# Transposing the second half of x1 on VectorE and through memory, in a post-norm transformer block on eight cores

**Profile.** The page is one execution under the profiler, slowest core; times in us unless marked ns, Lnnn a source line. Parts: engine busy times, 40 slices in busy tenths (PEclk is TensorE's granted clock), DMA queues, the critical chain, the costliest instruction groups (busy, mean ns, idle before and its releaser), DMA issues.

```text
span 100.9 us, 1609 instructions; the slowest of 8 cores (99.7 to 100.9 us)
## 1 busy us (share of the span) xinstructions
PE 95.1 (94%) x547; PEld 83.5 (83%) x547; DVE 77.3 (77%) x167; ACT 60.9 (60%) x103; POOL 34.6 (34%) x68
## 2 busy tenths in 40 slices
PE   5999989999999999999999999999999999999930
PEld 5789978888888888888888888887888988899920
DVE  1019288896999999998959979779979778685770
ACT  5026549999993999679500426348998466852030
POOL 0000100100285433454901845962391251304250
PEclk9999999999999999999999999999999999999995
DMA  2979999920000000000000000000000001100123
GB/s 31 252 164 355 316 331 237 318 110 0 0 3 0 0 0 3 6 0 0 0 0 0 0 0 10 0 0 0 0 0 0 0 0 67 44 3 31 73 104 104
DMA packets 2456, 6.46 MB, mean 64 GB/s; under 512 B 272, under 2 KB 784, under 8 KB 2192
## 3 DMA queue, kind: packets, MB, share of 16 engines
q1 hardware_dynamic: 2448, 6.36, 21.2%
HBM read 5.31 MB, written 1.05 MB: 63 GB/s over the span
## 4 chain that ended last, share of the span: by engine, by line
PE 80%; DMA 8%; DVE 2%; SPq 2%; issue 2%; ACT 1%; POOL 1%; POOLq 1%; ACTq 0%; DVEq 0%
PE psum L222 56%; PE psum L373 13%; DMA p_f<-in_x_t 8%; PE psum L372 6%; PE psum L369 2%; PE psum L395 2%; DVE g_lo L676 1%; PE psum L370 1%; SPq L193 1%; SPq L196 1%; ACT g_hi L510 1%; POOLq L42 1%; POOL rstd L898 1%; DVE stats L747 0%; DVE x L739 0%
## 5 line engine op out<-in xcount | busy, mean ns | idle before, releaser
L373 PE MATMUL psum<-v_hl,p_hi 128*128 128x512 f32 x56 | 20.0, 395 | 0.0
L532 ACT ACTIVATE x<-x,shift,rstd 128x256 f32<-128x256 f32 x11 | 6.6, 600 | 19.2 <-POOL shift L902 19.0
L372 PE MATMUL psum<-v_hl,p_lo 128*128 128x256 f32 x56 | 15.7, 280 | 0.0
L222 PE MATMUL psum<-xt_hi,g_lo 128*128 128x512 f32 x32 | 12.7, 396 | 0.3 <-DVE g_lo L676 0.3
L549 ACT ACTIVATE p_f<-psum,column 128x512 f32<-128x512 f32 x16 | 10.7, 687 | 3.3 <-PE psum L222 3.3
L222 PE MATMUL psum<-xt_hi,g_hi 128*128 128x512 f32 x32 | 12.5, 391 | 0.0
L222 PE MATMUL psum<-xt_lo,g_hi 128*128 128x512 f32 x32 | 12.5, 390 | 0.0
L373 PEld LDWEIGHTS psum<-v_hl,p_hi 128*128 128x128 f32 x56 | 10.5, 188 | 2.1
L720 DVE TENSOR_TENSOR p_lo<-p_f,p_hi 128x1024 fp32r<-128x1024 f32 x8 | 11.4, 1431 | 0.5 <-ACT p_hi L522 0.5
L898 POOL TENSOR_TENSOR rstd<-mean_var,neg_half 128x1 f32<-128x1 f32 x16 | 9.9, 617 | 3.7 <-DVE mean_var L751 3.7
L372 PEld LDWEIGHTS psum<-v_hl,p_lo 128*128 128x128 f32 x56 | 10.5, 188 | 0.4
(11 more groups left out here) (106 smaller groups left out, 223.3 us busy)
## 6 DMA issues: line engine op xcount, KB each, us to landing
tern_raw<-in_w_t SPq DMA_DIRECT2D x2, 1024.0 KB, 12.2
x<-in_x SPq DMA_DIRECT2D x2, 512.0 KB, 14.8
out<-x SPq DMA_DIRECT2D x3, 256.0 KB, 2.4
wqk<-in_w_qk SPq DMA_DIRECT2D x2, 257.0 KB, 3.5
p_f<-in_x_t SPq DMA_DIRECT2D x2, 256.0 KB, 5.5
p_f<-in_x_t SPq DMA_DIRECT2D x1, 512.0 KB, 8.2
wv_raw<-in_w_v SPq DMA_DIRECT2D x1, 256.0 KB, 6.7
out<-x SPq DMA_DIRECT2D x2, 128.0 KB, 1.9
```

What stands on the lines that cost most here:

```text
L222: last = nc.tensor.matmul(dst, lhs, rhs, start=start and n == 0, stop=stop and n == len(terms) - 1)
L372: nc.tensor.matmul(*low, start=False, stop=False)
L373: last = nc.tensor.matmul(*high, start=False, stop=j == TILES - 1)
L532: nc.scalar.activation(x1[:, i, :], x1[:, i, :], ACT.Identity, bias=shift[:, k:k + 1], scale=rstd[:, k:k + 1]).then_inc(normed_act, 1)
```

**Old kernel.**

| | us |
|---|---|
| time, median of 2 runs (103.19 to 103.83) | 103.51 |
| profiled execution's own time | 102.67 |
| its span, on the slowest core (all cores 99.7 to 100.9) | 100.9 |
| TensorE matmuls busy | 95.1 (94%) |
| VectorE busy | 77.3 (77%) |
| ScalarE busy | 60.9 (60%) |
| GpSimd busy | 34.6 (34%) |

**Task.**

```python
# x: 8 x 1024 x 256, float32; D = 256, FF = 1024
qkv = einsum('bsd,fd->bsf', x, W) + b
q, k, v = split(qkv, 3, axis=-1)
attn = softmax(einsum('bik,bjk->bij', q, k) / 256, axis=1)   # over i
x1 = layernorm(x + einsum('bij,bjk->bik', attn, v))
h = gelu(einsum('bsd,fd->bsf', x1, ternary(W1)) + b1)        # 1024 wide
out = layernorm(x1 + einsum('bsf,df->bsd', h, ternary(W2)) + b2)
```

**Change tried.** The second half of x1 is no longer transposed by TensorE. VectorE transposes it in blocks of 32 by 32 (`t_blocks`, one instruction for each of the four tiles), one transfer writes the 512 KB to a buffer in memory, and four transfers of 128 KB read it back with the blocks moved to their partitions. ScalarE and VectorE then make the high and low parts from SBUF and not from PSUM, with an access pattern that puts the tokens in order. The order of work on TensorE, ScalarE and VectorE is changed as well: output tiles 0, 1 and 2 are started early and split into two parts of four chunks, and so are tiles 3, 4 and 5. GpSimd's addition of b2 to the second half waits for the block transposes. `xt_lo` shares its memory with later buffers.

```diff
+        blocks = sb("blocks", [P, QS, DC, TPH, Q])
+        x1t_raw = sb("x1t_raw", [P, QS, DC, TPH, Q])
...
+        def t_ready(engine, half, c):
+            if half == 0:
+                engine.wait_ge(t_psum, c + 1)
+            else:
+                engine.wait_ge(x1t_moved, 16 * QS)
+
+        def t_raw(half, c):
+            return x1t_raw[:, :, c, :, :].rearrange("p a i q -> p i a q") if half else ps_t[:, c, :]
+
+        def t_parts(x1t, half, c):
+            return x1t[:, half, c, :].rearrange("p (i a q) -> p i a q", i=TPH, a=QS) if half else x1t[:, half, c, :]
...
+            sp.wait_ge(blocks_set, TPH)
+            sp.dma_start(moved, blocks[:].rearrange("p r c i q -> p (r c i q)")).then_inc(blocks_kept, 16)
+            sp.wait_ge(blocks_kept, 16)
+            moved_rows = moved.rearrange("(a d) (r f) -> d r a f", a=QS, r=QS)
+            for r in range(QS):
+                rows = slice(r * Q, (r + 1) * Q)
+                sp.dma_start(x1t_raw[rows].rearrange("d a c i q -> d a (c i q)"),
+                             moved_rows[:, r, :, :]).then_inc(x1t_moved, 16)
...
-            def transpose_half(half):
-                wait_normed(pe, TPH * (half + 1))
-                if half:
-                    pe.wait_ge(t_lo_set, DC)
-                else:
-                    pe.wait_ge(cols_loaded, 16)
-                    pe.wait_ge(exp_done, TILES)
+            def transpose_first():
+                wait_normed(pe, TPH)
+                pe.wait_ge(cols_loaded, 16)
+                pe.wait_ge(exp_done, TILES)
                 for c in range(DC):
                     for i in range(TPH):
-                        last = nc.tensor.transpose(ps_t[:, c, i * P:(i + 1) * P],
-                                                   x1[:, half * TPH + i, c * P:(c + 1) * P], identity)
+                        last = nc.tensor.transpose(ps_t[:, c, i * P:(i + 1) * P], x1[:, i, c * P:(c + 1) * P], identity)
                     last.then_inc(t_psum, 1)
...
-            mix_part(6, range(3)); transpose_half(0); mix_part(6, range(3, TILES))
+            mix_part(6, range(3)); transpose_first(); mix_part(6, range(3, TILES))
             mix_part(7, range(4)); ups([0]); mix_part(7, range(4, TILES)); ups([1, 2, 3, 4, 5])
-            transpose_half(1)
-            ups([6, 7]); down_part(0, range(5))
-            ups([8, 9, 10]); down_part(0, range(5, FC))
-            down(1)
-            ups([11, 12]); down(2)
-            ups([13, 14, 15]); down(3)
+            down_part(0, range(4))
+            ups([6])
+            down_part(1, range(4))
+            ups([7])
+            down_part(2, range(4))
+            for t in range(3):
+                down_part(t, range(4, FC))
+            ups([8, 9, 10, 11]); down_part(3, range(4))
+            ups([12]); down_part(3, range(4, FC))
+            ups([13]); down_part(4, range(4))
+            ups([14]); down_part(5, range(4))
+            ups([15])
+            down_part(4, range(4, FC))
+            down_part(5, range(4, FC))
             begin_last()
-            down(4)
-            down(5)
             down(6)
...
-                    act.wait_ge(t_psum, DC * half + c + 1)
-                    nc.scalar.activation(x1t_hi[:, half, c, :], ps_t[:, c, :], ACT.Copy).then_inc(t_hi_set, 1)
+                    t_ready(act, half, c)
+                    nc.scalar.activation(t_parts(x1t_hi, half, c), t_raw(half, c), ACT.Copy).then_inc(t_hi_set, 1)
...
-            gelus([1, 2, 3, 4])
+            gelus([1, 2, 3, 4, 5, 6, 7])
             t_high(1)
-            gelus([5, 6, 7])
-            gelus([8, 9, 10])
+            gelus([8])
             normalise(8)
+            gelus([9, 10])
+            normalise(9)
             gelus([11, 12])
-            normalise(9)
+            normalise(10)
             gelus([13, 14, 15])
-            normalise(10)
             seed_last()
             normalise(11)
...
+            def t_blocks(i):
+                wait_normed(dve, TPH + i + 1)
+                nc.vector.transpose(blocks[:, :, :, i, :],
+                                    x1[:, TPH + i, :].rearrange("p (c r d) -> p r c d", c=DC, r=QS)).then_inc(blocks_set, 1)
+
             def t_low(half):
                 for c in range(DC):
                     dve.wait_ge(t_hi_set, DC * half + c + 1)
-                    nc.vector.tensor_tensor(x1t_lo[:, half, c, :], ps_t[:, c, :], x1t_hi[:, half, c, :].bitcast(F32),
+                    nc.vector.tensor_tensor(t_parts(x1t_lo, half, c), t_raw(half, c), t_parts(x1t_hi, half, c).bitcast(F32),
...
             t_low(0)
             residuals([6])
+            residuals([7])
+            t_blocks(0)
+            t_blocks(1)
+            t_blocks(2)
             h_halves([0])
-            residuals([7])
-            h_halves([1])
             normalise(7)
-            h_halves([2, 3, 4])
+            t_blocks(3)
+            h_halves([1, 2, 3, 4, 5, 6, 7])
             t_low(1)
-            h_halves([5, 6, 7])
-            h_halves([8])
             residuals([8])
-            h_halves([9, 10])
             residuals([9])
-            h_halves([11, 12])
+            h_halves([8, 9])
             residuals([10])
+            h_halves([10, 11, 12])
+            residuals([11])
             h_halves([13, 14, 15])
-            residuals([11])
             residuals([12])
...
-                pool.wait_ge(t_psum, DC * (half + 1))
-                if half == 0:
+                if half:
+                    pool.wait_ge(blocks_set, TPH)
+                else:
+                    pool.wait_ge(t_psum, DC)
```

More of the change, by code:

```diff
@@ L19, with postln_block_kernel @@
 W1, W2 = 0, 1
-def postln_block_kernel(nc, x, x_t, w_qk, w_v, v_rows, cols, w1_t, w2_t, out):
+def postln_block_kernel(nc, x, x_t, w_qk, w_v, v_rows, cols, w1_t, w2_t, moved, out):
     S, D = x.shape
@@ L71, in postln_block_kernel @@
         CONSTS = 7
-        xt_hi, xt_lo = sb("xt_hi", [P, DC, S], F32R), sb("xt_lo", [P, DC, S], F32R)
+        xt_hi = sb("xt_hi", [P, DC, S], F32R)
         g_hi, g_lo = sb("g_hi", [P, DC, S], F32R), sb("g_lo", [P, DC, S], F32R)
@@ L92, in xt_raw @@
             return p_f[:].rearrange("p h n -> p (h n)")[:, DC * a:DC * b].rearrange("p (c n) -> p c n", c=DC)
+        Q = 32
+        QS = P // Q
         h_f = p_f[:].rearrange("p a (c n) -> p (a c) n", n=HALF)
@@ L98, in postln_block_kernel, with sb_early @@
         with ExitStack() as early:
-            def sb_early(name, shape):
-                return early.enter_context(nc.sbuf_tensor(name, shape, F32))
+            def sb_early(name, shape, dt=F32):
+                return early.enter_context(nc.sbuf_tensor(name, shape, dt))
             abs_w = sb_early("abs_w", [P, 2, D * FF // P])
@@ L105, in postln_block_kernel @@
             v_f = sb_early("v_f", [P, TILES, DV])
+            xt_lo = sb_early("xt_lo", [P, DC, S], F32R)
         wq, bq_bk, wk = wqk[:, :, 0:D], wqk[:, :, D:D + 2], wqk[:, :, D + 2:]
@@ L170, in postln_block_kernel @@
         t_psum, t_hi_set, t_lo_set = sem("t_psum"), sem("t_hi_set"), sem("t_lo_set")
+        blocks_set, blocks_kept, x1t_moved = sem("blocks_set"), sem("blocks_kept"), sem("x1t_moved")
         h_psum, gelu_done = sem("h_psum"), sem("gelu_done")
@@ L981 @@
     out = nc.dram_tensor("out_0", (S, D), _mybir.dt.from_np(x.dtype), kind="ExternalOutput").ap()
-    postln_block_kernel(nc, *args, out)
+    moved = nc.dram_tensor("moved", (P, S * D // 2 // P), _mybir.dt.from_np(x.dtype)).ap()
+    postln_block_kernel(nc, *args, moved, out)
     r = run(nc, in_maps, core_ids=list(range(CORES)))
```

**Estimate beforehand.** TensorE was taken to bound the stretch, running without a gap. From 103.5 us, less 0.9 for the transposes, plus 2.3 for the first wait and 1.7 for the last, came 106.6 us; range 104.5 to 109.5.

**After the run.** Change in run time: +8.7%.

The changed kernel takes 111.67 us (median of 11 runs) against 102.83 us for the kernel before (10 runs): a ratio of 1.0867, 95% interval 1.0834 to 1.09, so 8.9 us slower. Some executions are longer, by up to 12 us, with a lower granted clock on some cores: medians are of all executions, ratios and intervals leave those out. The forecast was 106.6 us with a range of 104.5 to 109.5; it started from 103.5 us, so it forecast 3.1 us of slowdown.

What follows compares the result with a forecast made beforehand.

Steps and rivals of the forecast that it cites:

- the first wait: TensorE at h chunks 1 to 3, after up 5: waits for VectorE's copies and subtractions, ending about 74.6 us; 2.3 us lost.
- The saving of 0.87 us: TensorE's eight transposes of the second half, 71.35 to 72.22 us: removing them saves 0.87 us if nothing else makes TensorE wait.
- The last wait: At the kernel's end, last subtraction 2.4 us after last up product, only three chunks (0.7 us) covering: 1.7 us more lost.
- The path by memory: Store 3.3, loads 3.7, copy and subtraction 2 us, from 71.2 to 80.2; barely hidden, as up 8 comes at about 81.1.

**Why the prediction was wrong.**

The direction was right and the size was not: 106.6 us forecast, 111.7 measured; in slowdown, 3.1 us against 8.9, as the kernel before measured 102.8 us and not the 103.5 that the sum started from. The main cause of the slowdown is that TensorE, which had worked without a gap, is made to ask for chunks of h that VectorE has not finished. On core 1 it stands for 4.3 us at chunks 1 to 3 of output tile 0, loses 2.7 us at the lower clock right after, and stands 1.2 us at chunks 6 and 7 and 1.7 us at the last chunks of tile 4. That is 9.9 us against 0.87 saved, and the kernel was 8.9 us slower. Of the forecast's sum, the term for the first wait was too small by 2.0 us, and the 2.7 us of the clock and the 1.2 us at chunks 6 and 7 were not in it.

- **The saving of 0.87 us** for TensorE's eight transposes was right and could never be more than that.
- **The wait for chunks 1 to 3, forecast at 2.3 us, was 4.3.** The forecast took VectorE's copies and subtractions at the pace of the trace before. But GpSimd's additions of b2, which had waited for TensorE's transposes, now start with the last block transpose, 1.0 us earlier against the end of up 5, while the block transposes push VectorE's passes back. So they run beside exactly these passes. (In the kernel before one subtraction beside them took 0.86 us in place of 0.69, which the forecast did not use.) Two subtractions took 2.35 us in place of 1.28, and three copies 2.20 in place of 1.14. With the additions put off until later, the passes were back at 1.28 and 1.14 although the 512 KB store still ran beside them, TensorE's wait was 2.1 us, and the time fell from 111.67 to 109.45 us. What is left, 2.1, is close to the forecast's 2.3. It is not the transfers that stretch the passes: with TensorE transposing and no transfer under way, three subtractions beside the additions took 2.92 us in place of 1.89. The Trainium skill, "SBUF — State Buffer", section "Who interferes with whom", says that a VectorE instruction with two inputs in SBUF contends with a GpSimd instruction that reads SBUF, and that one with at most one does not, outside the two-port modes. The trace agrees: the subtraction of two SBUF tensors was stretched, and in the kernel before the subtraction with one input in PSUM took 1.28 us for two beside the same additions. The same section lets copies in a two-port mode contend as well; no run shows the mode of the copy, but the copy was stretched too, to 0.95 us from 0.42.
- **The lower clock was not in the sum.** The granted clock fell from 1.00 to half after the waits, which cost 1.4 us on core 3 and 2.7 on core 1. The forecast priced the waits in a row only by their own length. The Trainium skill, "TensorE: Matmul & The Clock Gate", section "What's actually happening", has two rates for the engine's clock, the lower after idleness; the trace agrees, with 1.00 before and, from 74 to 78 us, 0.50 on core 0 and 0.62 on core 1, where the change falls inside the stretch.
- **A delay was not carried on.** Ups 6 and 7 stand behind the late parts of tiles 0 and 1, so their GELU, and chunks 6 and 7, come late too: 1.2 us, not foreseen. It belongs to the order of work: with the new order alone, and TensorE still transposing, the kernel took 105.67 against 102.67 us, of which 1.2 was this wait. Putting ups 6 and 7 first in the changed kernel brought it to 107.7 us, 4.0 less, against 2.2 less for the additions put off.
- **The last wait, forecast at 1.7 us, was 1.7.** TensorE waits for the last chunk of the hidden layer in tile 4, with only three chunks to cover it. This wait too is there with the new order alone.
- **The path by memory was hidden, as forecast, but by luck.** The forecast gave it 9.0 us from the last block transpose to the low part, 0.9 less than what was to hide it. With ups 6 and 7 first, where ScalarE takes the loads as they land, it took 10.4 us (71.0 to 81.4). The 512 KB store landed in 2.6 us (forecast 3.3), the four loads, issued 0.43 us apart, took from 73.7 to 79.5 (forecast 3.7 us), and copy and subtraction took 2.0, as forecast. In the changed kernel it stayed hidden because TensorE was late for other reasons: up 8 started at about 86.7 us on core 1. With the additions put off, ups 6 and 7 first and the end rearranged, all at once, up 8 started at 81.1 after a wait of 1.3 us and the kernel still took 107.07 us. With the move in the old order up 8 waited 5.1 us and the kernel took 112.16 us (one execution).

So of the 8.9 us, 3.0 (1.8 to 4.2) are the new order by itself and the rest, 5.9, the move within it. Of the 4.3 us at chunks 1 to 3, about 2.1 are GpSimd's contention. The 2.1 that stay with the additions put off are, by an estimate from the rows, the block transposes (0.36 us each, 1.4) ahead of the chunks together with the 0.87 us that TensorE's own transposes had covered, 2.3 in all; with the new order but without the move the wait was absent. How the loss at the lower clock splits between the waits was not measured, as each edit moved the clock as well, on some cores and not on others.

**What to carry to other kernels.**

Work taken off a saturated engine pays at most its own length on that engine (0.87 us here), and it had also been cover: check that whoever feeds the engine next is ready that much earlier, above all when the work lands on that feeder. When a wait is forecast, carry it on through the program order to what stands behind it, and price a cluster of waits on TensorE with the clock it may lose. Ask what the moved event had been releasing: here it let GpSimd start 1.0 us earlier, beside the very passes that had become critical. And when such work is only put off, look at what it will run beside next.

**What the runs showed of the hardware that was not expected.**

- GpSimd's 128x256 additions stretched VectorE's copy of 128x512 from SBUF to SBUF as well (0.95 against 0.42 us), and not only the subtraction with two SBUF inputs. GpSimd itself slowed less: 3.96 us for four, against 2.81 where VectorE stood idle but for the last 0.2 us (core 5 with the additions put off) and 3.31 where one subtraction fell among them.
- The 512 KB store from SBUF to memory, in whole rows, landed in 2.6 us on core 6 (2.8 on core 1) with all eight cores at it. The four loads of 128 KB took longer, 5.8 us in all, though they carry the same bytes.
- A restart after a wait cost TensorE about 0.1 us beyond the wait: the first product shows 0.38 us in place of 0.28, and the next starts 0.22 us behind it in place of 0.12.
- With the additions put off, the same waits took the clock down on four cores and not on the others of one execution (0.978 and 1.000 as means over the span); the spans were 106.3 to 106.8 us on the four and 104.8 to 105.5 on the others.
